# A megakernel of two attention layers and a mixture of experts: new instruction orders, experts summed in two PSUM banks, stores by pairs of tiles, 18 warm-up products for 28

### Which function is being tuned?

```python
x = x + tanh(g_xattn[0]) * L0_xattn(ctx, layernorm(x), mask)   # 2 heads of 64, RMS-normed q and k, keys from ctx and x
x = x + tanh(g_ffn[0])   * L0_ffn(layernorm(x))                # 8-bit activations, ternary weights, conv of 3, silu
x = x + tanh(g_xattn[1]) * L1_xattn(layernorm(x), ctx)         # 16 heads of 64, keys and values from ctx alone
x = x + tanh(g_ffn[1])   * L1_ffn(layernorm(x))
# L1_ffn: scores = sigmoid(xf @ gate_w.T); the two best of 8 experts
# for e: h = silu(routed @ w1[e].T) * (routed @ w3[e].T); out_r += where(m, h @ w2[e].T, 0)
# shared = silu(xf @ sw1.T) * (xf @ sw3.T) @ sw2.T; out = shared.at[tok_idx].add(out_r)
```

### Which lines change?

All four lists and the banks are new. On TensorE 19 `kT1.1` and `v1` steps stand ahead of the first `h0`, where 14 did, and all 24 ahead of the first `zT`, where 20 did; ahead of `y0.0` there are 12 of them where there were 7, and all four `v0` steps where there were three. The sum of the experts lies in two banks, one for each pair of tiles. The ninth expert's step is split into `f1` for the first pair and `f1b` for the second; `out` and the store go by pairs. Statistics of the last layer norm are taken tile by tile (`stats3`). `WARM` is 18 in place of 28. `ACT`, `DVE` and `POOL` are reordered to match, and cut here, as are the banks.

```diff
 PE = """
-    kT1.0.1 kT1.0.0 kT1.0.7 kT1.0.4 kT1.0.6 kT1.0.5 kT1.0.2 kT1.0.3 lnT.0 kT1.1.7 cnT.0 kT1.1.3 qk0.1 qk0.0 qk0.3
-    cnT.1 v0.1 qk0.2 lnT.1 v0.0 qk0.4 qk0.5 qkT0.1 qkT0.0 qk0.6 qk0.7 qkT0.2 qkT0.3 v0.2 S0.0 qkT0.4 qkT0.5 kT1.1.1
-    v1.3.0 qkT0.6 v1.6.0 wsum qkT0.7 P0T.1 v1.0.0 P0T.0 v1.5.0 pv0.0 S0.1 y0.0 v1.2.0 kT1.1.5 v1.1.1 v0.3 P0T.3 v1.6.1
-    v1.1.0 P0T.2 v1.7.1 pv0.1 kT1.1.6 xqT.0 y0.1 h0.0.1 h0.0.0 h0.0.3 kT1.1.0 v1.3.1 v1.0.1 v1.4.1 kT1.1.2 h0.0.2
-    v1.7.0 zT.0.1 xqT.1 zT.0.3 zT.0.0 h0.1.1 zT.0.2 h0.1.2 h0.1.0 s2b.0 h0.1.3 v1.2.1 zT.1.1 f0.0 zT.1.2 zT.1.3 v1.5.1
-    zT.1.0 v1.4.0 kT1.1.4 s2b.1 xT1.0 qT1.0.6 qT1.0.1 qT1.0.4 f0.1 qT1.0.0 qT1.0.3 qT1.0.7 qT1.0.5 qT1.0.2 S1.0 xT1.1
-    S1.2 qT1.1.7 qT1.1.1 S1.1 qT1.1.4 qT1.1.2 qT1.1.5 qT1.1.0 P1T.1 S1.3 qT1.1.6 P1T.0 qT1.1.3 pv1.0 S1.6 P1T.3 P1T.5
-    S1.4 P1T.2 y1.0 pv1.1 P1T.4 P1T.7 S1.5 pv1.2 y1.1 P1T.6 S1.7 P1T.8 pv1.3 y1.2 P1T.9 P1T.10 P1T.11 pv1.4 pv1.5 y1.3
-    P1T.12 y1.4 P1T.15 P1T.14 y1.5 P1T.13 xT3.0 pv1.7 gate.0 pv1.6 y1.7 y1.6 cwT.0 G.0.0 cwb.0.5 cwb.0.1 cwb.0.6
-    cwb.0.7 cwb.0.3 cwb.0.2 U.0.0 G.0.1 U.0.1 cwb.0.4 f1.0.0 U.0.2 G.0.2 G.0.4 G.0.3 U.0.3 U.0.4 G.0.5 U.0.5 G.0.6
-    U.0.6 G.0.7 U.0.7 xT3.1 cwb.0.8 f1.0.1 G.1.0 f1.0.2 gate.1 G.0.8 f1.0.3 U.1.0 U.0.8 f1.0.4 cwT.1 f1.0.5 cwb.1.5
-    cwb.1.2 cwb.1.4 cwb.1.7 cwb.1.1 cwb.1.3 cwb.1.8 f1.0.6 G.1.2 f1.0.7 U.1.2 G.1.3 cwb.1.6 f1.0.8 U.1.3 U.1.1 G.1.1
-    G.1.5 G.1.6 U.1.5 G.1.4 f1.1.0 U.1.4 f1.1.1 U.1.6 f1.1.2 G.1.7 f1.1.3 U.1.7 f1.1.4 G.1.8 f1.1.5 U.1.8 f1.1.6
-    f1.1.7 f1.1.8
+    kT1.0.1 kT1.0.2 kT1.0.5 kT1.0.6 kT1.0.4 kT1.0.0 kT1.0.7 kT1.0.3 kT1.1.6 kT1.1.7 v1.1.0 v1.3.0 lnT.0 cnT.0 kT1.1.0
+    kT1.1.2 qk0.2 qk0.3 cnT.1 qk0.1 lnT.1 qk0.0 v0.0 qk0.4 qk0.6 qk0.5 qkT0.3 kT1.1.5 qkT0.2 v0.1 qkT0.1 qk0.7 qkT0.0
+    kT1.1.3 S0.0 qkT0.4 qkT0.5 v0.3 kT1.1.4 kT1.1.1 qkT0.7 qkT0.6 wsum v1.0.0 P0T.1 S0.1 P0T.0 v1.7.0 pv0.0 v0.2 y0.0
+    P0T.2 v1.3.1 v1.1.1 P0T.3 v1.2.1 v1.4.1 pv0.1 v1.6.1 y0.1 v1.5.1 xqT.0 v1.5.0 h0.0.3 h0.0.0 h0.0.2 h0.0.1 v1.6.0
+    v1.7.1 v1.0.1 v1.2.0 v1.4.0 zT.0.3 xqT.1 zT.0.1 h0.1.1 zT.0.2 zT.0.0 h0.1.2 h0.1.3 s2b.0 h0.1.0 zT.1.1 f0.0 zT.1.3
+    zT.1.2 zT.1.0 xT1.0 s2b.1 qT1.0.6 qT1.0.1 qT1.0.3 qT1.0.5 f0.1 qT1.0.2 qT1.0.4 qT1.0.7 qT1.0.0 S1.0 xT1.1 S1.1
+    qT1.1.6 qT1.1.5 qT1.1.0 qT1.1.1 qT1.1.4 P1T.1 S1.2 P1T.3 qT1.1.3 S1.3 qT1.1.2 P1T.0 qT1.1.7 P1T.2 pv1.0 S1.4 pv1.1
+    P1T.5 y1.0 P1T.7 S1.5 P1T.4 S1.7 pv1.2 P1T.9 P1T.6 y1.1 pv1.3 P1T.11 S1.6 P1T.8 y1.3 P1T.10 pv1.4 P1T.15 pv1.5
+    y1.2 P1T.13 y1.4 P1T.14 P1T.12 y1.5 xT3.0 pv1.6 gate.0 pv1.7 y1.6 y1.7 cwT.0 G.0.0 cwb.0.1 cwb.0.4 cwb.0.2 cwb.0.8
+    cwb.0.3 U.0.0 G.0.1 U.0.1 G.0.2 f1.0.0 G.0.4 f1.0.1 xT3.1 cwb.0.5 cwb.0.6 U.0.2 G.0.3 U.0.3 cwb.0.7 gate.1 G.0.5
+    U.0.5 G.0.6 U.0.6 U.0.4 G.1.0 f1.0.2 cwT.1 f1.0.3 cwb.1.5 cwb.1.3 cwb.1.1 f1.0.4 G.0.7 f1.0.5 U.0.7 U.0.8 G.1.1
+    cwb.1.4 f1.0.6 cwb.1.2 G.0.8 f1.0.7 G.1.2 f1.0.8 U.1.2 U.1.3 G.1.3 G.1.5 U.1.0 f1b.0 cwb.1.6 U.1.1 f1.1.0 G.1.6
+    U.1.6 cwb.1.7 f1.1.1 G.1.4 f1.1.2 U.1.4 cwb.1.8 f1.1.3 U.1.5 U.1.7 f1.1.4 G.1.8 f1.1.5 G.1.7 f1.1.6 U.1.8 f1.1.7
+    f1.1.8 f1b.1
 """
...
-WARM = 28
+WARM = 18
...
 def results(step):
 
-    if step[0] == "f1":
-        return [step[:2]]
+    if step[0] in ("f1", "f1b"):
+        return [("f1", step[1], n) for n in ((1,) if step[0] == "f1b" else range(len(BANKS_OF[step])))]
     return [(*step, n) for n in range(2)] if len(BANKS_OF[step]) == 2 else [step]
 
 
 def emptied(result):
 
     name, a = result[0], result[1:]
+    if name == "f1":
+        return ("out", *a)
     return (EMPTIED[name], 2 * a[0] + a[1]) if name in ("S0", "S1") else (EMPTIED[name], *a)
 
 
...
         def half(g):
             return slice(g * HALF, (g + 1) * HALF)
 
+        def pair(g, k):
+            return slice(g * HALF + 2 * k, g * HALF + 2 * k + 2)
+
         def tiles(g):
             return range(g * HALF, (g + 1) * HALF)
 
...
             sp.dma_start(w3[:, :, :], w3_d.rearrange("p (e d) -> p e d", d=P)).then_inc(s["in_w3"], 16)
             out_v = out_d.rearrange("(t p) d -> p t d", p=P)
             for g in range(2):
-                need(sp, "out", g)
-                sp.dma_start(out_v[:, half(g), :], outb[:, half(g), :]).then_inc(s["out_done"], 16)
-            sp.wait_ge(s["out_done"], 32)
+                for k in range(2):
+                    need(sp, "out", g, k)
+                    sp.dma_start(out_v[:, pair(g, k), :], outb[:, pair(g, k), :]).then_inc(s["out_done"], 16)
+            sp.wait_ge(s["out_done"], 64)
 
         @block.gpsimd
         def _(pool):
...
                     done(pool.tensor_scalar(bo1, bo1, gates[:, 1:2], None, ALU.mult), *step)
                 elif name == "rstd":
                     k, g = a
-                    pool.wait_ge(*at["stats", k, g])
+                    if k < 3:
+                        pool.wait_ge(*at["stats", k, g])
+                    else:
+                        for t in tiles(g):
+                            need(pool, "stats3", t)
                     need(pool, "consts0")
                     var = mv[:, k, half(g), 1]
                     if k == 0:
...
                         need(dve, "x1", g)
                     elif k == 2:
                         need(dve, "x2", g)
-                    else:
-                        for t in tiles(g):
-                            need(dve, "x3", t)
                     for t in tiles(g):
-                        i = dve.bn_stats(stats[:, t, :], (x, x1, x2, x3)[k][:, t, :])
+                        i = dve.bn_stats(stats[:, t, :], (x, x1, x2)[k][:, t, :])
                     link(i)
                     if k == 0:
                         for t in tiles(g):
...
                     for t in tiles(g):
                         i = dve.bn_aggr(mv[:, k, t, :], stats[:, t, :])
                     done(i, *step)
+                elif name == "stats3":
+                    t = a[0]
+                    dve.wait_ge(*at["x3", t])
+                    need(dve, "stats", 2, t // HALF)
+                    link(dve.bn_stats(stats[:, t, :], x3[:, t, :]))
+                    done(dve.bn_aggr(mv[:, 3, t, :], stats[:, t, :]), *step)
                 elif name == "cnorm":
                     dve.wait_ge(*at["rstd", 0, a[0]])
                     for t in tiles(a[0]):
...
                     need(dve, "silu", g, e)
                     if i >= 4:
                         need(dve, "f1", *divmod(i - 4, EN))
+                        if i - 4 == EN - 1:
+                            need(dve, "f1b", 0)
                     done(dve.tensor_tensor(hd[:, i % 4, :], sl[:, i % 3, :], ps("U", g, e)[:, :], ALU.mult), *step)
                 elif name == "out":
-                    g = a[0]
+                    g, k = a
                     for e in range(EN):
                         need(dve, "f1", g, e)
+                    if k == 1:
+                        need(dve, "f1b", g)
                     need(dve, "xqT", g)
-                    done(dve.scalar_tensor_tensor(outb[:, half(g), :], grouped(ps("f1", g, 0)[:, :], D), gates[:, 3:4],
-                                                  x3[:, half(g), :], ALU.mult, ALU.add), *step)
+                    done(dve.scalar_tensor_tensor(outb[:, pair(g, k), :],
+                                                  grouped(ps("f1", g, 0, n=k)[:, 0:2 * D], D), gates[:, 3:4],
+                                                  x3[:, pair(g, k), :], ALU.mult, ALU.add), *step)
 
         @block.tensor
         def _(pe):
...
                         need(pe, "xT3_out", g)
                         src = xT3[:, half_tokens(g)]
                     i = mm(out[:, :], w[:, e, :], src)
-                elif name == "f1":
-
-                    g, e = a
+                elif name in ("f1", "f1b"):
+
+
+                    g, e = a if name == "f1" else (a[0], EN - 1)
                     wait(pe, s["in_w2"], 16)
                     pe.wait_ge(*at["hid", g, e])
-                    for m in range(HALF):
-                        i = mm(out[:, m * D:(m + 1) * D], hd[:, (g * EN + e) % 4, m * P:(m + 1) * P], w2[:, e, :],
-                               start=e == 0 and m == 0, stop=e == EN - 1)
+                    for m in range(HALF) if e < EN - 1 else range(2) if name == "f1" else range(2, HALF):
+                        out = ps(*step, n=m // 2) if e < EN - 1 else ps(*step)
+                        i = mm(out[:, m % 2 * D:(m % 2 + 1) * D], hd[:, (g * EN + e) % 4, m * P:(m + 1) * P], w2[:, e, :],
+                               start=e == 0 and m % 2 == 0, stop=e == EN - 1)
                 done(i, *step)
 
 
```

More of the change, by code:

```diff
@@ L16 @@
+    U.1.6 cwb.1.7 f1.1.1 G.1.4 f1.1.2 U.1.4 cwb.1.8 f1.1.3 U.1.5 U.1.7 f1.1.4 G.1.8 f1.1.5 G.1.7 f1.1.6 U.1.8 f1.1.7
+    f1.1.8 f1b.1
 """
 ACT = """
-    kT1_out.0.1 kT1_out.0.0 kT1_out.0.7 kT1_out.0.4 kT1_out.0.6 gates kT1_out.0.5 kT1_out.0.2 kT1_out.0.3 lnT_out.0
-    kT1_out.1.7 cnT_out.0 kT1_out.1.3 sq.1 sq.0 sq.3 cnT_out.1 v0_out.1 sq.2 lnT_out.1 v0_out.0 sq.4 sq.5 qkT0_out.1
```

(40 more changed lines are left out.)

### What does the profiler show before the change?

One profiled execution on the slowest core, in us unless ns is written; L12 is line 12 of the kernel. 1 busy time (PEld: TensorE's weight loads), 2 busy tenths in 40 slices (PEclk: granted clock), 3 DMA queues, 4 the chain that ended last, 5 costly groups with the idle time before them and its releaser, 6 DMA issues.

```text
span 200.8 us, 5183 instructions
## 1 busy us (share of the span) xinstructions
PE 185.5 (92%) x2106; PEld 124.5 (62%) x2106; DVE 143.4 (71%) x354; ACT 113.0 (56%) x233; POOL 67.3 (34%) x81
## 2 busy tenths in 40 slices
PE   7998999799998858899999989699999999999992
PEld 5556985564544344536579979699654477645772
DVE  1788777365568899668889896584798667886621
ACT  2387869789699984455775857636413322114110
POOL 7896995042192445050462264440100000000000
PEclk9999999999999999999999999999999999999999
DMA  6990000000300000500000000000000000010001
GB/s 185 326 287 38 3 2 2 3 3 0 116 5 0 0 0 15 224 2 3 3 5 3 3 3 3 3 0 3 2 3 0 0 0 0 3 52 0 3 0 52
DMA packets 3481, 6.81 MB, mean 34 GB/s; under 512 B 321, under 2 KB 1826, under 8 KB 3458
## 3 DMA queue, kind: packets, MB, share of 16 engines
q1 hardware_dynamic: 2736, 5.42, 8.8%
q10 hardware_dynamic: 722, 1.06, 1.7%
HBM read 5.95 MB, written 0.52 MB: 32 GB/s over the span
## 4 chain that ended last, share of the span: by engine, by line
PE 70%; DVE 10%; ACT 7%; POOL 6%; issue 4%; DMA 2%; ACTq 0%; DVEq 0%; POOLq 0%
PE bank L868 61%; PE bank L864 8%; DMA x<-in_x_dram 2%; ACT yz L544 2%; POOL rs L418 2%; ACT xn L526 2%; DVE yz L655 1%; ACT yz L543 1%; POOL yz L440 1%; DVE yz L757 1%; DVE yz L735 1%; DVE stats L644 1%; ACT layer L507 1%; POOL onesf L377 1%; DVE amc L741 1%
## 5 line engine op out<-in xcount | busy, mean ns | idle before, releaser
L868 PE MATMUL bank<-v,wc 128*128 128x512 f32 x64 | 29.9, 595 | 0.0
L610 ACT ACTIVATE yz<-bank 128x512 f32<-128x512 f32 x18 | 10.7, 597 | 29.1 <-PE bank L868 29.1
L451 POOL TENSOR_TENSOR layer<-layer,rr 128x512 f32<-128x512 f32 x16 | 16.4, 1042 | 24.1 <-DVE rr L794 24.1
L868 PEld LDWEIGHTS bank<-w,yz 128*128 128x128 f32 x144 | 18.2, 191 | 6.5 <-issue 6.1
L868 PE MATMUL bank<-w,yz 128*128 128x128 f32 x144 | 19.2, 278 | 0.0
L851 DVE TENSOR_TENSOR yz<-yz,bank 128x512 f32<-128x512 f32 x18 | 12.2, 685 | 8.5 <-PE bank L868 7.7
L868 PEld LDWEIGHTS bank<-v,wc 128*128 128x128 f32 x64 | 11.2, 190 | 10.3 <-issue 9.4
L868 PE MATMUL bank<-wc,ctxT 96*128 96x512 f32 x32 | 16.0, 596 | 0.0
L868 PE MATMUL bank<-w_o,layer 128*128 128x128 f32 x128 | 15.8, 278 | 0.0
L868 PE MATMUL bank<-xT,w_q 128*128 128x512 f32 x32 | 15.2, 606 | 0.7 <-issue 0.7
L868 PE MATMUL bank<-ctxT,wc 96*128 96x512 f32 x32 | 15.3, 596 | 0.0
(11 more groups left out here) (151 smaller groups left out, 381.1 us busy)
## 6 DMA issues: line engine op xcount, KB each, us to landing
wc<-in_w_dram SPq DMA_DIRECT2D x2, 576.0 KB, 4.3
w<-in_w_dram SPq DMA_DIRECT2D x1, 576.0 KB, 3.7
x<-in_x_dram ACTq DMA_DIRECT2D x2, 256.0 KB, 5.7
w<-in_w_dram SPq DMA_DIRECT2D x1, 512.0 KB, 8.9
w_q<-in_wq_dram SPq DMA_DIRECT2D x1, 512.0 KB, 10.6
w_o<-in_wo_dram SPq DMA_DIRECT2D x1, 512.0 KB, 11.4
out_dram<-xq SPq DMA_DIRECT2D x2, 256.0 KB, 2.2
ctx<-in_ctx_dram ACTq DMA_DIRECT2D x2, 192.0 KB, 4.6
```

What stands on the lines that cost most here:

```text
L451: done(pool.tensor_tensor(e, e, rr1[:, u, :].unsqueeze(2).broadcast_to([P, C1, HD]), ALU.mult), *step)
L610: done(act.activation(sl[:, i % 3, :], ps("G", g, e)[:, :], ACT.Silu), *step)
L868: return pe.matmul(out, lhsT, rhs, start=start, stop=stop, skip_group_check=True)
```

### How fast was the old version?

| | |
|---|---|
| time, median of 3 runs | 203.81 us (202.19 to 204.61) |
| profiled execution | 202.48 us, span 200.8 us |
| TensorE products (PE) busy | 185.5 us, 92% of the span |
| TensorE weight loads (PEld) | 124.5 us, 62% |
| VectorE (DVE) | 143.4 us, 71% |
| ScalarE (ACT) | 113.0 us, 56% |
| GpSimd (POOL) | 67.3 us, 34% |
| granted TensorE clock | 0.998 of full speed |
| chain that ended last | PE 70%, DVE 10%, ACT 7%, POOL 6%, issue 4%, DMA 2% |

### Faster or slower?

Change in run time: +1.4%.

The changed kernel takes 205.7 us (median; 205.6 to 207.58), the kernel before 204.21 us on the same chips. The ratio is 1.0141 with a 95% interval of 1.008 to 1.0202: slower by 1.4%, 2.9 us. The ratio compares fast executions alone, while the 204.21 us takes in a slow one of 205.99 us. The profiled execution took 205.67 us, with a span of 203.9 us, 3.1 us more than before, and a mean granted clock of 0.964.

What follows compares the result with a forecast made beforehand. It took TensorE as never idle from 130 us to its last product, and engine order as deciding its idle time before that. Sum: 203.8 - 0.5 (end) - 0.7 (start) - 1.8 (idle time) = 200.8 us, range 197.8 to 204.3.

Steps and rivals of the forecast that it cites:

- idle time of TensorE counted as won: Before 130 us: new order moves instruction fetches and eases ScalarE at 60 to 80 us; 1.8 us won of about 9.
- The named way to slower: Five more key and value steps ahead of y0.0 delay a DVE-bound chain, TensorE idles later; near 206 us; slower over 1%: 0.15.
- The last block was taken as unable to lose: From 130 us to its last product TensorE never idles, so only less work or a shorter end can help there.
- Start: Ten fewer products of zeros before the first real product free up to about 1.4 us; 0.7 us counted, since loads must land.
- The end by pairs: First pair's add and store run beside the last four products, last add half as long; 0.5 us counted.

### Why was the prediction wrong?

The forecast was 200.8 us (197.8 to 204.3), faster by 1.5%. The changed kernel took 205.7 us, and by the ratio to the kernel before, 1.0141, it is slower by 1.4%.

- **Main cause.** In the changed kernel the granted clock of TensorE falls to half (0.51 from 73 to 87 us, 1.2 GHz), in the stretch from the transposed scales of the first half's z (s2b.0) to the first scores of the second attention (S1.0). That stretch takes 26.53 us in place of 24.01, the largest of the losses. Of the 2.5 us, 1.8 us lie behind the start of the query products (qT1), which run at half pace: eight of them took 5.12 us, and 3.70 where the clock was 1.00. The other 0.8 us lie ahead of it. With VectorE's and GpSimd's order for the second half put back as it was, the clock stayed at half (0.51 and 0.54) and the stretch took 28.11 us. With products of zeros in TensorE's waits besides, the clock was 1.00, the stretch took 24.48 us, and the kernel 204.73 us, by its ratio still 1.1% above before. These two runs differ in the zeros alone, so in this order the clock is the cause of the longer stretch.
- **What the new order of VectorE and GpSimd adds is not separated.** It puts the maxima for the second half's scales (am2.1) behind the norm of x for the second attention (xnorm.2.0), which comes when GpSimd has done three convolution pieces and a bias. Zeros in the waits of this order kept the clock at 1.00 to 82 us, and the second half's scales still came at 82.81 us (82.82 without the zeros). But up to the first query product the two orders took much the same time with zeros, 14.68 us in the new and 14.46 in the old. That run then lost the clock in the waits around the scales, eight query products took 5.30 us, and the kernel 206.55 us; the new order with zeros up to the queries was not tried.
- **The step that failed: idle time of TensorE counted as won.** The forecast counted 1.8 us of about 9 us of waits as won, by waits on issue that move and by key and value steps taken out of the stretch from 60 to 80 us, where ScalarE is busy. The waits on issue did shrink, from 4.5 us to 1.6 (that they are instruction fetches, as the forecast read them, no run shows), and those behind ScalarE's v copies, 2.7 us, went away. Others took their place, 4.1 us behind its silu in place of 1.0 and 2.1 us for a normed x in place of 0.4: over the span TensorE idles for 14.7 us in place of 15.3, and that gain lies at the end. Its products became longer instead, 189.2 us busy in place of 185.5, a term that the sum did not have. The steps taken out had also kept TensorE at work: in 60 to 80 us it is busy 13.92 us in place of 15.40, and with four value steps put back there the clock was 1.00 from 73 to 82 us in place of 0.51.
- **The clock was not in the sum.** In the trace of before the granted clock was 1.00 in every stretch to 190 us. In the changed kernel it was 0.83 from 60 to 80 us and 0.66 in the ten microseconds behind. The Trainium skill, page "TensorE: Matmul & The Clock Gate", in its Part 1 on the clock gate, says that the throttled state is the default and that activity releases it. This case agrees as to the activity: with products of zeros in the waits the clock was 1.00 from 73 to 91 us, where it was 0.51 and 0.54 without them. The old order is not far from a fall either: in a trace of the kernel before, with its last block alone changed, the clock was 0.86 from 73 to 82 us. It was back at 1.00 for the query products, and the stretch took 24.54 us in place of 24.01.
- **The named way to slower came near in its number, and only in part by its reason.** It gave 206 us, since five more key and value steps would delay the first attention's output product (y0.0) and TensorE would idle later, once all of them are spent. y0.0 did come 1.9 us later although the first real product came 0.8 us sooner, and 1.4 us of that were left at s2b.0; no run took these five steps back. TensorE does lack the steps later, but what it lost there is pace and not idle time in sum. With four value steps put back into that stretch, in the new order, the clock fell later (0.64 from 82 to 91 us), and the kernel took 207.92 us.
- **The last block was taken as unable to lose.** The forecast said that only less work or a shorter end can help where TensorE never idles. It can also get slower with the same work: 1.5 us, for the most part, it seems, since the bf16 broadcast products of the router (cwb) stand in nine runs between f32 products where they stood in five. With six of them taken out of their runs in the kernel before, its last block took 2.38 us more, 0.36 us for each run more without a wait of 0.23. In the changed kernel TensorE counts as busy throughout the block, so no wait shows it. That its four runs more cost the same there is carried over from that run.
- **Start and end came out near their size, the start perhaps by luck.** The first real product stood 0.8 us sooner with ten products of zeros fewer (0.7 forecast). But with all 28 of them, in the kernel with its last block alone changed, they took 4.54 us in place of 5.36, and the first real product stood at 5.49 us, as in the changed kernel (5.50). The end by pairs gave 0.7 us from the last products to the end of the span (0.5 forecast).

What stays open: what the new order of VectorE and GpSimd costs with the clock kept at 1.00 up to the queries, what the later y0.0 costs, and what the second bank costs. With the order put back and zeros, the span was still 1.9 us above before: s2b.0 came 1.8 us later, and the last block was the new one.

### What carries over to other kernels?

A stretch that goes from engine to engine is not judged by TensorE's idle time alone: read the granted clock next to the waits, and count what products at half pace cost. Work that can stand anywhere may be worth more as a filler than as a step done early: in the same order the clock was 1.00 from 73 to 82 us with four value steps there, and 0.51 without. When a repair brings nothing, check whether a second cost took its place before dropping it, and measure it between steps that the repair does not move. Here, measured from a step that it did move, an order seemed to give 2.9 us, and up to the query products it gave nothing (15.27 us in place of 15.09). Keep small bf16 products between f32 products together in runs; each run taken apart cost 0.36 us here, with TensorE busy throughout but for 0.23 us.

### What the chip showed beyond that

- Products of zeros held the granted clock at 1.00 from 73 to 91 us where it was 0.51 and 0.54 without them, with 76 of them in the waits.
- A lone bf16 product of 512 columns and 24 rows between f32 products cost about 0.3 us more than one in a run: 0.09 ahead of it, 0.09 in it and 0.11 in the f32 products behind.
- With 18 products of zeros at the start the first real products are not always at full pace: in the execution with four value steps put back the first 20 took 10.76 us, in the changed kernel 8.82. The granted clock in its records is 1.00 there, so the cause is open.
